# Row-maxima chunks spread evenly over the blocks of two attention stages, reciprocals and normalizations in other units

## The diff under test

The biased stage's chunks are spread 2 to every block instead of 1, 2, 2, 3, 3, 2, 1, 2; the causal stage had 2 to every block and keeps them. In the biased stage the usual pair's jobs for the sums of rows go from units 3 and 11 to 5 and 13 (pairs at a turn of batches keep theirs). Reciprocals of the four quarters and the normalizations of both halves are attached to other units in both stages; for causal pairs two of the eight reciprocals and one normalization go to a later unit.

```diff
--- before.py
+++ after.py
@@ -66,7 +66,7 @@
         self.mx = [(i, c) for i in range(NB) for c in range(2) if not causal or 4 * c <= i]
         self.NMX = len(self.mx)
         self.mt_unit = 14
-        self.mx_blocks = [2] * 6 if causal else [1, 2, 2, 3, 3, 2, 1, 2]
+        self.mx_blocks = [2] * (self.U // 2)
         self.lead = sum(self.mx_blocks[self.U // 2 - (1 if causal else 2):])
         self.sums = 11 if causal else 14
         self.near_units = [u for u, (c, j) in enumerate(self.units) if self.near(c, j)]
@@ -117,7 +117,7 @@
                 n += 1
         turn = p == NPAIR - 2 and b + 1 < B
         after = p == 0 and b > 0
-        plan = {"item": (2, 4, 8, 10), "v": (1, 14), "rs": (3, 11)}
+        plan = {"item": (2, 4, 8, 10), "v": (1, 14), "rs": (5, 13)}
         if turn:
             plan = {"v": (1, 2), "xt": (3, 4), "rs": (5, 11), "item": (6, 7, 8, 9)}
         elif after:
@@ -143,21 +143,22 @@
             out[u].append(("t", b - 1, k))
         if self.causal and p == 1 and b > 0:
             out[1].append(("t", b - 1, 1))
+        late = 2 * g - 1, 2 * g - 2
+        if self.causal:
+            places = ((8, 2 * g, 0), (8, 2 * g, 1), (2, late[1], 2), (2, late[1], 3), (plan["rs"][0] + 1, late[0], 0),
+                      (plan["rs"][0] + 1, late[0], 1), (6, late[0], 2), (6, late[0], 3))
+        elif after:
+            places = ((14, 2 * g, 0), (0, late[1], 1), (0, late[1], 2), (2, late[1], 3),
+                      (4, late[0], 0), (6, late[0], 1), (6, late[0], 2), (6, late[0], 3))
+        else:
+            places = ((14, 2 * g, 0), (0, late[1], 1), (0, late[1], 2), (2, late[1], 3),
+                      (6, late[0], 0), (6, late[0], 1), (8, late[0], 2), (8, late[0], 3))
+        for u, s, n in places:
+            if s >= 0:
+                out[u].append(("recip", s, n))
         if g > 0:
-            at = plan["rs"][0] + 1
-            for n in range(4):
-                out[at + n // 2 * 2].append(("recip", 2 * g - 1, n))
-            out[at + 3].append(("norm", 2 * g - 1))
-        at = plan["rs"][1] + 1
-        for n in range(2):
-            out[at + (0 if self.causal else 2 * n)].append(("recip", 2 * g, n))
-        for n in range(2, 4):
-            if self.causal:
-                out[at + 2].append(("recip", 2 * g, n))
-            elif g > 0:
-                out[0].append(("recip", 2 * g - 2, n))
-        if g > 0:
-            out[1].append(("norm", 2 * g - 2))
+            out[3].append(("norm", 2 * g - 2))
+            out[7 if self.causal or after else 9].append(("norm", 2 * g - 1))
         if p == 1 and b > 0:
             for n, u in enumerate((3, 4, 5, 6, 7, 8, 10) if self.causal else (5, 6, 7, 8, 9, 10, 12)):
                 out[u].append(("ln", b - 1, n))
@@ -735,9 +736,8 @@
                         dve.wait_ge(cut_hi, t[1] + 1)
                         tt(side_lo[:, :], raw[:, :], f32(side_hi[:, :]), ALU.subtract).then_inc(cut_lo, 1)
                 late = of_kind(second, MISC)
-            if not st.causal:
-                for n in range(2, 4):
-                    reciprocals(2 * GP - 2, n)
+            for n in range(2 if st.causal else 1, 4):
+                reciprocals(2 * GP - 2, n)
             for n in range(4):
                 reciprocals(2 * GP - 1, n)
             for c in range(2):
```

## The computation

```python
# layer 0, causal
scores = einsum('bach,baCh->bacC', k, q)
attn = softmax(where(causal, scores, -MASK_VAL) / sqrt(64), axis=-1)
out = einsum('aeh,bach->bce', W_O, einsum('bacC,baCh->bach', attn, v))
...
# layer 2, every query against every key, with a relative-position bias
scores = einsum('bqhd,bkhd->bhqk', q, k) * SM_SCALE + bias
attn = softmax(scores, axis=-1)
out = einsum('bhqk,bkhd->bqhd', attn, v).reshape(b, s, H * DK) @ Wo
...
x = layernorm(x + layer(x))
```

## Baseline

| | |
|---|---|
| time, median of 3 | 4651.94 us (4646.51 to 4652.59) |
| profiled execution | 4654.45 us, span 4652.9 us |
| busy, whole span | PE 3957.9 us (85%), DVE 3257.8 (70%), POOL 2930.2 (63%), ACT 1939.5 (42%) |
| busy, 2800 to 4400 us (biased stage) | PE 1429.59 us, DVE 1190.38, POOL 1071.56, ACT 656.43; granted clock 0.98 |
| busy, 100 to 1450 us (causal stage mostly) | PE 1184.38 us, DVE 946.57, POOL 826.50, ACT 573.50; granted clock 0.93 |

### Its profile

One profiled execution on the slowest core, in us unless ns is written; L12 is line 12 of the kernel. 1 busy time (PEld: TensorE's weight loads), 2 busy tenths in 40 slices (PEclk: granted clock), 3 DMA queues, 4 the chain that ended last, 5 costly groups with the idle time before them and its releaser, 6 DMA issues. The chain is left out here.

```text
span 4652.9 us, 63434 instructions
## 1 busy us (share of the span) xinstructions
PE 3957.9 (85%) x22554; PEld 2238.5 (48%) x22554; DVE 3257.8 (70%) x5656; ACT 1939.5 (42%) x3478; POOL 2930.2 (63%) x2164
## 2 busy tenths in 40 slices
PE   5989998999868889889999748899889988988864
PEld 3555554555445555555555324444444444444433
DVE  3776776767577777877877447776777677767726
ACT  1443443434345455454554214443344344434422
POOL 0675666656626776877877707675676666757740
PEclk6999999999979999999999859999999999999987
DMA  3000000000020000100000031121221111212111
GB/s 51 14 14 14 23 14 23 14 9 6 1 71 26 22 22 26 35 26 26 31 26 1 5 69 28 28 35 27 39 33 28 28 37 30 39 27 33 18 50 33
DMA packets 98042, 125.91 MB, mean 27 GB/s; under 512 B 28896, under 2 KB 76448, under 8 KB 97728
## 3 DMA queue, kind: packets, MB, share of 16 engines
q1 hardware_dynamic: 97728, 121.86, 12.0%
HBM read 103.69 MB, written 18.12 MB: 26 GB/s over the span
## 5 line engine op out<-in xcount | busy, mean ns | idle before, releaser
L776 POOL TENSOR_TENSOR s_psum_p<-s_psum_p,s_prob 128x1024 f32<-128x1024 f32 (+3 forms) x640 | 1329.6, 2078 | 476.3 <-ACT s_prob L510 426.0
L510 ACT ACTIVATE s_prob<-s_sT 128x1024 f32<-128x1024 f32 (+2 forms) x896 | 805.9, 932 | 999.8 <-PE s_sT L391 551.6
L411 PE MATMUL s_pv<-s_prob,s_vp 128*64 128x512 f32 (+3 forms) x3584 | 819.8, 580 | 4.9 <-POOL s_prob L761 4.9
L370 PE MATMUL s_mx<-s_bh,s_ah 64*128 64x512 f32 (+3 forms) x1792 | 419.8, 464 | 249.9 <-DVE s_bm L613 108.3
L776 POOL TENSOR_TENSOR s_psum_p<-s_prob 128x1024 f32<-128x1024 f32 (+1 forms) x128 | 286.2, 2236 | 391.0 <-ACT s_prob L510 388.3
L1670 POOL TENSOR_TENSOR s_psum_p<-s_psum_p,s_prob 128x1024 f32<-128x1024 f32 x192 | 462.0, 2406 | 106.5 <-ACT s_prob L1393 104.5
L613 DVE CUSTOM_DVE_ANT_0 s_mx<-s_mx,s_strip 128x512 f32<-128x512 f32 x640 | 428.9, 712 | 129.9 <-PE s_mx L370 129.6
L1393 ACT ACTIVATE s_prob<-s_sT 128x1024 f32<-128x1024 f32 x256 | 262.7, 1026 | 580.5 <-PE s_sT L1257 580.4
L662 DVE RECIPROCAL s_recip<-s_recip 128x128 f32<-128x128 f32 x512 | 452.5, 921 | 31.6 <-ACT s_recip L458 31.6
L370 PEld LDWEIGHTS s_mx<-s_bh,s_ah 64*128 64x128 f32 x1792 | 174.7, 191 | 592.5 <-DVE s_bm L613 186.2
L603 DVE TENSOR_REDUCE s_bm<-s_mx 128x8 f32<-128x1024 f32 (+3 forms) x384 | 367.5, 957 | 124.6 <-PE s_mx L370 115.7
(11 more groups left out here) (251 smaller groups left out, 7578.2 us busy)
## 6 DMA issues: line engine op xcount, KB each, us to landing
s_strip<-bias_rows SPq DMA_DIRECT2D x256, 144.0 KB, 5.8
s_wr<-gated_weights SPq DMA_DIRECT2D x32, 960.0 KB, 4.8
s_near<-bias_rows SPq DMA_DIRECT2D x256, 48.0 KB, 2.0
x<-s_x SPq DMA_DIRECT2D x12, 512.0 KB, 3.2
s_x<-x SPq DMA_DIRECT2D x8, 512.0 KB, 5.2
gated_weights<-s_side_hi SPq DMA_DIRECT2D x8, 480.0 KB, 2.6
gated_weights<-s_side_lo SPq DMA_DIRECT2D x8, 480.0 KB, 2.9
s_x<-in_L_attn_x_dram SPq DMA_DIRECT2D x4, 512.0 KB, 4.3
```

The source lines that it names most:

```text
L370: last = mm(mx[:, hd, 0:hi], ah[heads(hd), g % 3, i * P:(i + 1) * P], bh[heads(hd), g % 3, c * CH:c * CH + hi], start=True, stop=True)
L411: last = mm(pv[heads(hd), lo:CH], vp[:, g % 2, j, heads(hd)], prob[:, k % PR, hd, lo:CH], start=j == 0, stop=end)
L510: nc.scalar.activation(prob[:, k % PR, :, lo:CH], sT[:, k % 2, :, lo:CH], ACT.Exp, scale=st.scale).then_inc(exp_done, 1)
L776: nc.gpsimd.tensor_tensor(out[:, :, lo:CH], src, p[:, :, lo:CH], ALU.add)\
```

## A guess before measuring

TensorE was taken to set the pace in the biased stage, losing time to the one maxima buffer. Net 2.3 - 0.5 - 0.5 = 1.3 us a pair, 32 pairs, 42 us: 4610 us, range 4565 to 4660.

## On the chip

New time over old: 0.9568, so faster.

The changed kernel takes 4449.18 us (median of 4 runs, 4442.77 to 4450.33) against 4649.23 us before: ratio 0.9568, 95% interval 0.9556 to 0.958, 200 us faster. The profiled execution took 4442.77 us, its span 4441.0 us.

What follows compares the result with a forecast made beforehand.

Steps and rivals of the forecast that it cites:

- the mechanism in the biased stage: Second attention stage: TensorE loses time mostly waiting for the one row-maxima buffer until VectorE reads the last chunk, about 4 us a pair.
- In the causal stage ... two reciprocals and one normalization move later, which I put at nothing.: Causal stage: chunks stay as they are; moving two reciprocals and one normalization later was forecast to change nothing.
- Each such block waits twice ... two such blocks a pair make 2.3 us.: Biased stage's three-chunk blocks: two waits each, 0.57 and 0.59 us, 2.3 us a pair at some 48 us; should go.
- Something is given back: Biased stage: new waits of 0.5 us in the crowded blocks, and a net 0.5 us for the moved jobs, per pair.
- The crowded blocks 0 and 1: Biased stage: extra chunks, near biases and reciprocals give VectorE about 6 us each, as long as the block; 0.5 us new waits.
- The wait of the second sums-of-rows job behind the maxima's rows: Biased stage: the job now waits until VectorE has written the transposed maxima's rows, perhaps 1 us; its earlier wait goes.
- The wait of 0.75 us behind the reciprocal of block 6 should shrink.: Biased stage: this TensorE wait, 0.75 us before the change, was expected to shrink; no separate saving was stated.
- The strongest way to the other side: Biased stage: row-sum job stalls 2 us a pair, crowded blocks 1.5; 38 us slower, 4690 us; chance of slower 0.19.

## Review

### Why the prediction was wrong

The prediction said 4610 us, 42 us faster, with 4565 to 4660 us as its range. The time is 4449 us, 200 us faster. The direction and the mechanism in the biased stage were right; the size was off by almost five, and one whole stage was left out.

**The main cause, measured.** In both attention stages TensorE goes from pair of heads to pair of heads in blocks, and in each block it also multiplies row maxima of a later pair, a chunk at a time, into one buffer. It sets the pace, and it stops where VectorE has not yet read the chunk in that buffer. With only the biased stage's chunks spread two to a block (no block has three any more) the kernel is 108 us faster, with only that stage's sums, reciprocals and normalizations moved 41 us, and with only the causal stage's two reciprocals and their normalization moved 68 us. The three make 217 us; together they bring 200 us. The 17 us counted twice lie in block 3 of the biased pair, whose wait both biased parts shorten: its idle time was 2.43 us before, 0.81 and 1.15 us with one of them, and can't fall below the 0.00 us of the full change. Alone they take 2.50 and 1.86 us off the block, together 3.80 us, 0.56 us less than the sum; in the whole usual pair it is 0.50 us less, 16 us in 32 pairs.

**"In the causal stage ... two reciprocals and one normalization move later, which I put at nothing."** This is the step that failed outright: 68 us. The reasoning stopped at the fact that the chunks stay. But two reciprocals, 1.75 us of VectorE, stood at the end of block 5, the last of a pair, which TensorE passes in 3.95 us, and the next pair's first chunk had to wait behind them. TensorE idled 1.88 us in block 0 of a usual pair (one away from the change of batches) in the mean, and 0.59 us after. Moving the normalization alone changed nothing (ratio 0.9997), and two more reciprocals in block 5 made the neighbouring block 1.90 us longer and the kernel 81 us slower. The wait was to be seen in the trace before the change: a timeline of a usual causal pair shows TensorE idle for 1.52 us ahead of block 0's second chunk, released by VectorE's read of the first.

**"Each such block waits twice ... two such blocks a pair make 2.3 us."** The mechanism was right, the term was mis-sized. The waits of 0.57 and 0.59 us were read in a pair at a turn of batches, whose reciprocals of that kind come a block later. In a usual pair two reciprocals stand ahead of each three-chunk block's first chunk, and the four waits of one such pair are 1.76, 0.58, 1.06 and 0.40 us: 3.8 us. Spreading the chunks alone brought 108 / 32 = 3.4 us a pair. The pair's length was misread too: most usual biased pairs took 51.2 us, not some 48.

**"Something is given back": 1 us a pair.** The crowded blocks 0 and 1 cost nothing: with the chunks spread alone they take 5.86 and 7.10 us in a usual pair, against 5.85 and 7.10 before, and in the full change block 0 takes 5.86 us. VectorE had 6 us of work there by the durations, and TensorE 5.9 us to get through, but TensorE stops only when the one chunk it needs is unread. The share of VectorE's time in use didn't say that; the order of its jobs did. The wait of the second sums-of-rows job behind the maxima's rows came as forecast, 1.07 us in block 6. The two sums-of-rows jobs in their new places cost more than in the old ones: with them alone put back, the kernel takes 4432.3 us, 17 us less than the full change. But the moved jobs as a whole, put at a loss of 0.5 us a pair, gained 41 us: the prediction had no term for the two reciprocals that no longer stand ahead of block 3 (its idle time went from 2.43 to 1.15 us by this part alone).

**"The wait of 0.75 us behind the reciprocal of block 6 should shrink."** Right, and it was worth more than counted: block 7 idled 1.12 us before in a usual pair, nothing after. It did not shrink with the chunks alone (1.37 us). With the full change but the sums of rows in their old places it is 0.30 us, so the reciprocals and normalizations took off most of it and the sums of rows the rest.

**The sum, redone.** The chunks alone were forecast at 2.3 - 0.5 = 1.8 us a pair, 58 us, and brought 108; the biased stage's other jobs at -0.5 us a pair, -16 us, and brought 41; the causal stage at nothing, and brought 68. So 42 + 50 + 57 + 68 - 17 counted twice = 200 us.

**The clock.** Less waiting also went with a higher granted clock. From the first causal scores to the last its mean was 0.93 with two more reciprocals in block 5, 0.95 before, and 0.99 after. From 100 us to the last causal scores the traces of these three kernels have 174.3, 106.6 and 23.9 us at 1.2 GHz, the rest at 2.4 GHz. In the changed kernel each of the six falls between 200 and 1150 us came after TensorE had waited 2.2 to 2.3 us. It moves by itself too: with the normalization alone moved there were 85.3 us, and the stage was 9.6 us shorter than before with nearly the same waits (58.3 and 60.7 us). Ten usual causal pairs ran wholly at 2.4 GHz both before and after; they took 32.79 and 31.35 us in the mean, 1.44 us less, 46 us in 32 pairs (in most of them block 0 went from 5.6 to 4.0 us). By that some 46 of the 70 us are waits removed and some 24 us the clock that came back with them. This split is an estimate from one pair of traces.

**The strongest way to the other side** was that the sums-of-rows job and the crowded blocks would cost 3.5 us a pair. They cost about 0.5 us: 17 us in 32 pairs for the job, nothing for the blocks.

A page of the Trainium skill, "Perfetto Trace Analysis" (section "Optimization Strategy"), says of the engine that should be saturated that the same gap repeating over a stretch can mean too few buffers for the next tile. The traces agree that such a gap was there, in block 0 of the usual causal pair (1.88 us of idle time in the mean), and that one maxima buffer was behind it. They add that no second buffer was needed to be rid of most of it: with the order of VectorE's jobs alone it fell to 0.59 us.

### What to carry to other kernels

Where a single buffer passes between two engines, look at what stands in the reader's queue ahead of its next read, above all at the end of the pacing engine's shortest block: there two reciprocals, 1.75 us of VectorE, cost TensorE 1.6 us a pair at 2.4 GHz and 1.9 us with the lower clock that followed, while in the causal blocks 1 and 4 the same work cost nothing. Before sizing a change, read one usual period of every stage that the diff touches, and not one period at a boundary; a line that only moves two small jobs can be worth as much as the one that the change seems to be about. Of a bundle, try the parts: here one of them cost 17 us that the rest hid.

### What was unexpected in the hardware's numbers

A reciprocal of 128x128 elements takes VectorE 921 ns in the mean, 7.2 ns a column, where a reduction over 128x1024 takes 1.23 us, 1.2 ns a column. The Trainium skill's page "VectorE: DVE Perf Modes" (section "First, the fixed hardware budget") says that Reciprocal runs on iterative divide operations with a repeat count of 8. No run here shows that count; what the trace shows is a cost about six times the reduction's a column, so the eight reciprocals of a pair are 7.4 us.

A wait costs TensorE a little more than the idle time in front of the matmul. In the kernel before a chunk behind a wait in a three-chunk block started at 3541.33 us, 1.20 us after the last third product of the scores ahead of it had started (3540.13 us), with 0.57 us of idle shown. In a block without a wait the same step took 0.45 us (3528.09 to 3528.54 us), so that wait cost 0.75 us.
